# Turning the last block's normed rows on TensorE, pacing the Wv load, and queueing some turns a unit later

### What is the reference?

```python
# L0_attn_x: (2, 8192, 1024); causal attention with one head of width 1024, then a mixture of experts
def attn(x, W, b):
    q, k, v = split(x @ W + b, 3)
    logits = where(tril == 0, -9e15, q @ k.T / sqrt(1024))
    return softmax(logits) @ v

def moe(x):
    topw, topi = top_k(softmax(x @ router_w), 2)          # 2 of 8 experts
    routed = sum of topw * (silu(x @ w1[e]) @ w2[e]) over the two
    gate, up = split(x @ shared_gate_up, 2)
    shared = sigmoid(x @ shared_gate_w) * ((silu(gate) * up) @ shared_down)
    return routed + shared

x = x + attn(layernorm(x), ...)
x = x + moe(layernorm(x), ...)
```

### What was edited?

It does six things. The rows of block 7 are turned by `pe_turn` (eight TensorE transposes against a unit matrix, then one ScalarE copy) at units 68 and 69, four tiles in each, and no longer by eight DMA transposes; the unit matrix is loaded again, into `ident1`, at unit 67. Own tiles 2 and 3 are normed between the pieces of the first projection and no longer ahead of it. The third projection goes from unit 2 to unit 3. Fewer norm steps are emitted in the first two units (5 and 7, not 9 and 9), and 7, not 5, in those behind. Each of the eight parts of the Wv load waits for the scores of its own unit (9 to 16). The DMA turn of the second normed rows (`turn_xf`) is queued one unit later for tiles 0 to 11.

```diff
+    def norm_steps(jobs):
+        out_ = []
+        for i in range(len(jobs) + 1):
+            out_ += [lambda i=i: ln_stats(jobs[i])] if i < len(jobs) else []
+            out_ += [lambda i=i: ln_norm(jobs[i - 1], False)] if i > 0 else []
+        return out_
...
-    def pe_turn(jb, b, free):
-        PE.wait(jb["normed"], k_id0, free)
+    def pe_turn(jb, b, free, unit=ident0, k_unit=k_id0):
+        PE.wait(jb["normed"], k_unit, free)
...
-            out=jb["xt"], in_=bank_bf[b].rearrange("p (d n) -> p d n", d=8), func=AF.Identity), k)
+            out=jb["xt"], in_=bank_bf[b].rearrange("p (d n) -> p d n", d=8), func=AF.Identity), k,
+            *[f() for f in jb["xt_free"]])
...
-    for jb in second[3:]:
-        ln_stats(jb)
-        ln_norm(jb, True)
...
+            if d2 in between:
+                between[d2]()
...
-        xf_turned[t] = SP.dma(lambda e: e.dma_start_transpose(qt_cols(t), xf[f][:]), d_xf[f], a, k)
...
+    def turn_xf(t):
+
+        xf_turned[t] = SP.dma(lambda e: e.dma_start_transpose(qt_cols(t), xf[t % 2][:]), d_xf[t % 2], ret[t]["xf"],
+                              ret[t]["wv"])
...
-    project_at = [1, 2, 4, 5, 6, 7, 8]
+    project_at = [1, 3, 4, 5, 6, 7, 8]
...
+        retire_at.setdefault(x0 + (3 if t < 12 else 2), []).append((turn_xf, t))
...
-    project(0)
+    project(0, {1: lambda: ln_stats(own[2]), 2: lambda: ln_norm(own[2], True),
+                3: lambda: ln_stats(own[3]), 4: lambda: ln_norm(own[3], True)})
...
+        if x == first_of_block[NKB - 2] + 1:
+            k_id1 = SP.dma(lambda e: e.dma_start(out=ident1[:], in_=idenh), d_ident, block_done[NKB - 3])
+        for j in {68: [0, 1, 2, 3], 69: [4, 5, 6, 7]}.get(x, []):
+            i = ring_n[0] % 3
+            ring_n[0] += 1
+            ring_free[i] = pe_turn(kv[NKB - 1, j], 4 + i, ring_free[i], ident1, k_id1)
...
+            POOL.wait(qk_tok[x])
             k_wv[0] = POOL.dma(lambda e, w=w: e.dma_start(out=WV[:, w], in_=wvh[:, w]), d_wv, proj_done[7])
...
-                n = 9 if x < 2 else 5
+                n = 7 if x else 5
...
-                    steps = ln_steps([kv[NKB - 1, j] for j in range(8)])
+                    steps = norm_steps([kv[NKB - 1, j] for j in range(8)])
```

More of the change, by code:

```diff
@@ L311, in build_program @@
     XT_last = at("XT_last", 8192, BF16, 4096 * 6)
+    ident1, d_ident = at("ident1", 128, BF16, 131072), slots("ident", 1)[0]
     def xn_at(kb, j):
@@ L401, in build_program @@
     bank_bf = [v.bitcast(BF16) for v in bank]
-    def pe_turn(jb, b, free):
-        PE.wait(jb["normed"], k_id0, free)
+    def pe_turn(jb, b, free, unit=ident0, k_unit=k_id0):
+        PE.wait(jb["normed"], k_unit, free)
         for d in range(8):
             fn = lambda e, d=d: e.transpose(bank_bf[b][:, d * 128:d * 128 + 128],
-                                            jb["xn"][:, d * 128:d * 128 + 128], ident0[:])
+                                            jb["xn"][:, d * 128:d * 128 + 128], unit[:])
             if d < 7:
@@ L502, in build_program, with project @@
     sq_ready = {}
-    def project(p):
+    def project(p, between={}):
         if p == 0:
@@ L850, in build_program @@
     first_steps = ln_steps([own[t] for t in range(4, NT)])
[L851 to L854, removed]
-    project_at = [1, 2, 4, 5, 6, 7, 8]
+    last_steps = norm_steps([kv[1, j] for j in range(8)])
+    project_at = [1, 3, 4, 5, 6, 7, 8]
     steps = []
@@ L903, in build_program @@
             softmax(x)
-        for step, t in sorted(retire_at.get(x, []), key=lambda v: (retire_d, retire_c, retire_b, retire_a).index(v[0])):
+        for step, t in sorted(retire_at.get(x, []), key=lambda v: (retire_d, retire_c, retire_b, turn_xf, retire_a).index(v[0])):
             step(t)
@@ L981, in build_program @@
     ident = at("ident", 128, BF16, 208896)
-    d_xn, d_ident = slots("xn", 2)
+    d_xn = slots("xn", 1)[0]
     def load_rows(queue, ex, *after):
```

### Where does the old version spend its time?

The page is one execution under the profiler, slowest core; times in us unless marked ns, Lnnn a source line. Parts: engine busy times, 40 slices in busy tenths (PEclk is TensorE's granted clock), DMA queues, the critical chain, the costliest instruction groups (busy, mean ns, idle before and its releaser), DMA issues.

```text
span 1284.8 us, 18844 instructions; the slowest of 8 cores (1262.2 to 1284.8 us)
## 1 busy us (share of the span) xinstructions
PE 1137.4 (89%) x6360; PEld 579.4 (45%) x6360; DVE 580.6 (45%) x1276; ACT 464.2 (36%) x899; POOL 265.7 (21%) x439
## 2 busy tenths in 40 slices
PE   4978998789988989998875779799999999989896
PEld 1555763334433434443322324344665556655432
DVE  3556355256656656576573754411111111101386
ACT  1345435134444544546353535412322223222200
POOL 4310111010121022121130032250112221221241
PEclk9899999899999999999896989899999999999989
DMA  9865546657786786977789796498299999999988
GB/s 176 198 195 114 125 116 110 104 111 136 144 166 159 129 183 156 204 161 182 146 161 167 117 135 117 78 184 149 55 223 227 220 233 220 226 235 204 293 284 328
DMA packets 248028, 220.74 MB, mean 172 GB/s; under 512 B 186868, under 2 KB 193140, under 8 KB 247928
## 3 DMA queue, kind: packets, MB, share of 16 engines
q0 software_dynamic: 51888, 124.83, 45.2%
q1 hardware_dynamic: 196040, 94.65, 35.2%
HBM read 174.35 MB, written 47.19 MB: 172 GB/s over the span
## 4 chain that ended last, share of the span: by engine, by line
PE 52%; DMA 16%; DVE 12%; ACT 9%; issue 7%; SPq 2%; POOL 1%; DVEq 0%; another core or an unknown queue 0%; ACTq 0%; POOLq 0%
PE po L1186 10%; PE sp L1163 9%; PE po L643 9%; PE sp L828 7%; PE sp L580 6%; DMA PT<-P 5%; DMA gb<-Y,lohi 5%; PE po L522 4%; DVE per_unit L598 3%; PE po L704 3%; ACT P L610 2%; DMA WKT<-wkt 2%; DVE O L656 2%; SPq L289 1%; PE sp L992 1%
## 5 line engine op out<-in xcount | busy, mean ns | idle before, releaser
L643 PE MATMUL po<-XN,PT 128*128 128x512 bf16 x1064 | 253.9, 393 | 53.0 <-DMA PT<-P 38.0
L580 PE MATMUL sp<-XT,QT 128*128 128x512 bf16 x1064 | 243.7, 381 | 10.8 <-DMA XT<-XN 6.9
L643 PEld LDWEIGHTS po<-XN,PT 128*128 128x128 bf16 x1064 | 105.6, 101 | 193.7 <-issue 81.5
L580 PEld LDWEIGHTS sp<-XT,QT 128*128 128x128 bf16 x1064 | 102.2, 98 | 133.6 <-issue 17.3
L1199 DVE COPY ys<-po 128x1024 f32<-128x1024 f32 x35 | 42.9, 1225 | 222.6 <-PE po L1186 222.6
L828 PE MATMUL sp<-QT,WGU 128*128 128x512 bf16 x512 | 114.6, 384 | 8.4 <-DVE HB L843 8.4
L656 DVE SCALAR_TENSOR_TENSOR O<-O,per_unit,po 128x512 f32<-128x512 f32 x112 | 80.6, 742 | 52.3 <-PE po L643 50.0
L608 ACT ACTIVATE per_unit<-nm,s_q 128x1 f32<-128x1 f32 x72 | 21.2, 295 | 225.2 <-DVE nm L605 98.4
L1170 ACT ACTIVATE hT<-sp 128x640 bf16<-128x640 f32 x64 | 44.9, 704 | 115.2 <-PE sp L1163 111.4
L598 DVE TENSOR_REDUCE per_unit<-sp 128x1 f32<-128x1024 f32 (+1 forms) x72 | 83.5, 1160 | 2.0 <-DVE sp L596 0.5
L610 ACT ACTIVATE P<-sp,per_unit 128x1024 bf16<-128x1024 f32 (+1 forms) x72 | 76.8, 1067 | 14.3 <-DMA QT<-P 3.7
(11 more groups left out here) (162 smaller groups left out, 1368.8 us busy)
## 6 DMA issues: line engine op xcount, KB each, us to landing
Y<-ys SPq DMA_DIRECT2D x40, 512.0 KB, 8.2
O<-xkv POOLq DMA_DIRECT2D x68, 256.0 KB, 6.6
xs<-xkv POOLq DMA_DIRECT2D x56, 256.0 KB
xn<-G SPq DMA_DIRECT2D x8, 1280.0 KB, 19.6
xr<-xkv POOLq DMA_DIRECT2D x16, 512.0 KB, 4.8
W<-w1p POOLq DMA_DIRECT2D x32, 256.0 KB, 15.9
W<-w2p POOLq DMA_DIRECT2D x32, 256.0 KB, 17.9
SW<-w1p POOLq DMA_DIRECT2D x32, 256.0 KB, 22.8
```

The lines of the kernel that those rows point to most:

```text
L580: fn = lambda e, d=d, h=h: e.matmul(sp[j][:, h * 512:h * 512 + 512], QT[:, d * 2048 + t * 128:d * 2048 + t * 128 + 128], xt_of(kb)[:, h * ...
L643: fn = lambda e, c=c, h=h, i=i: e.matmul(ring[i], PT[p][:, c * 128:c * 128 + 128], xn_at(kb, c)[:, h * 512:h * 512 + 512], start=(c == 0), ...
```

### How long did it take before?

| | |
|---|---|
| Time, median of 3 runs | 1275.22 us (1270.70 to 1277.96) |
| The profiled execution's own time, and its span on the slowest core | 1286.34 us, 1284.8 us |
| TensorE busy | 1137.4 us (89%) |
| VectorE, ScalarE, GpSimd busy | 580.6, 464.2, 265.7 us |
| Attention units, 56 to 820 us of the span: TensorE busy, mean granted clock | 662.11 of 764 us, 0.95 of full |

### What was predicted before the run?

TensorE was taken as busy nearly all of the attention, so only gaps and slow matmuls behind them could be won. Gains of 5, 6 and 3 us with block 7 even sum to -14, 11 counted: 1264 us, between 1250 and 1276.

### Did it help?

The kernel now needs 0.89% less time.

The changed kernel took 1263.62 us in the median of its six runs (1259.62 to 1266.65). Against the kernel before on the same chips the ratio is 0.9911, 95% interval 0.9885 to 0.9936: about 11.3 us less (of 1273.6, the median of the runs of before that went with the experiments), between 8.2 and 14.6. In some executions, whatever the kernel, the cores of one die show a lower granted clock and the time is some per cent longer; all times and ratios here are of the others. The profiled execution took 1259.62 us, its slowest core 1258.2 us; the granted clocks of the eight cores are 0.964 to 0.973, where they were 0.960 to 0.967.

The account below looks back on a forecast made before the run.

Parts of the forecast that it names:

- four parts: First units 5 us, paced Wv load 6, later turns of tiles 0 to 11 3, block 7 even; sum -14 us.
- gaps that open again: A closing gap often opens as another wait in the same unit, so 11 of the 14 us were counted.
- the pacing of the Wv load: At 234 us, the 7.73 us wait for turned weights and slow matmuls behind it should mostly go; counted 6 us.
- The slow matmuls behind the main wait: Behind the wait at 234 us, 16 matmuls ran about 1.9 us over a full-clock 3.6; this should mostly go.
- The first units: Interleaving own tiles 2 and 3, fewer steps and moving the third projection win about half of 10.4 us: 5 us.
- three gaps: TensorE gaps in the first units ending on VectorE, 3.72, 2.93 and 3.77 us, each from norm work ahead of an eviction.
- Queueing the turns of normed rows later: Tiles 0 to 11: weights no longer stand behind rows not yet normed; queue stood 68.4 us, TensorE rarely saw it: 3.
- Block 7 on TensorE: Cost about 4.0 us of transposes and 8.2 of ScalarE copies, against eight transposes leaving the DMA queue; taken as even.
- half of tile 12's wait of 7.36 us: Wait at 757.8 us: perhaps half goes as eight transposes leave the DMA queue, with the slow matmuls behind it.
- this way to the slower side: Units 68 and 69: 8.2 us copies and 4.0 transposes on the path, early gains 5: 1282 us; slower by over 0.5%, 0.11.

### Why was the prediction right in its total, and wrong in its parts?

The forecast was 1264 us and the measured median 1263.6. That the total fits this closely is luck: two of four parts gave less than forecast, one gave more, and 3 us had been taken off the sum for gaps that open again.

The main cause is the pacing of the Wv load. With its waits taken out of the kernel after, the ratio to before went from 0.9911 to 0.9970, 7.5 of the 11.3 us, and the stretch in which the load falls from 94.1 back to 102.4 us, where before had 102.3; added alone to the kernel before, they made it 92.9; with the load left out of the kernel before it was 88.9. The whole time shows it less firmly from the other side: with the waits alone, the kernel before took 1268.38 and 1271.88 us in two runs, 2 to 5 us less. The mechanism that was forecast is the one seen: fewer bytes beside the turned weights. In the kernel before, on the slowest core of its profile, GpSimd issued seven of the eight parts between 212 and 221 us, and the SyncE queue, just then at the turned weights of one unit, took 9.65 us to hand over that transpose; on the same core of the kernel after it took 5.85, and 1.22 with no Wv at all. The size was forecast at 6 us, and the stretch gave 8.2. TensorE's wait for those weights went from 7.73 to 3.34 on that core, and a later one on turned weights, 2.83 us at 279 us, became 0.86, with the 16 matmuls behind it at 3.61 where they had taken 5.29. The slow matmuls behind the main wait, which were forecast to go too, stayed on this core, 6.38 us where they had taken 5.47; on six of the eight cores they ran in 3.61. The Trainium skill's page "DMA: Bandwidth & Descriptors", section "Issuing engines are not separate DMA queues", says that transfers from all issuing engines run on the same 16 DMA engines and interleave there. The traces agree with that: loads that GpSimd issued made SyncE's transposes slow. The same section calls the issuing time usually small beside the transfer; here it was 9.65 us with the load and 1.22 without, so beside a load the measurement decides otherwise.

The first units were forecast at 5 us, about half of three gaps. They gave 4.8 in the trace (the first projection, 12.5 to 7.7 us on the median core), and with these changes alone the kernel's ratio was 0.9936, which is 8.2 us with an interval from 4.1 to 12.4. But the reason holds for the first of the three steps only. The 4.8 us lie in the first projection, where only the norming of two tiles between its pieces acts; moving the third projection one unit later and dealing out fewer steps in the first units gave at most 1 us up to the eighth projection (115.4 to 115.6 us with them and without, on the median core), and the gap of 3.77 us was there again as 4.08 and 1.29. The three steps were not run one by one.

Queueing the turns of normed rows later was forecast at 3 us and gave none that the traces show. The step that failed was to count part of the queue's standing time as TensorE's. The queue stood 36.7 us less on these rows, but with the turns put back to their old unit the stretch that holds them took 394.7 us against 396.1, and TensorE's waits for turned weights from 300 to 650 us came to 6.6 us against 8.2. That kernel's ratio, 0.9942 (0.9900 to 0.9983), is 3.9 us above that of the kernel after but overlaps it, so a small gain is not ruled out. That TensorE, two units behind the softmax, was busy in any case when weights came earlier is argued and not shown.

Block 7 on TensorE was forecast as even, and that is the part that failed: it costs about 3 us. With its rows turned by DMA again the stretch from tile 11's product with Wv to the first gate and up product took 57.5 us, not 62.6; three kernels with the change have 61.3 to 62.6, five without it 56.5 to 58.3. Some 1.5 of these 4 to 5 us are won just ahead, between tile 10's product and tile 11's (10.9 to 11.1 us against 11.7 to 13.2), where the changed kernels emit fewer norm steps in a unit; that this is the reason was not tried. The time of the whole kernel agrees (ratio 0.9879) but its interval, 0.9794 to 0.9965, cannot show it. The gain that was counted against the cost, half of tile 12's wait of 7.36 us for its turn, was read from the one core with the longest: on the median core this wait was 3.3 us before, 3.1 with the DMA turns put back and 1.9 in the kernel after. The forecast had named this way to the slower side, TensorE waiting in order at units 68 and 69, but as the sum of copies and transposes, 12.2 us with nothing else lost. What the trace shows is another wait, for an eviction on VectorE: 7.8 to 8.9 us on every core of the three kernels with the change. The timeline of all engines of the kernel after, on the same core as above:

```profile
686.19 0.61 PE L414 MATMUL po<-ident,xs 128*128 128x128 bf16 x8
...
687.70 0.30 ACT L616 ACTIVATE per_unit<-nm,s_q 128x1 f32<-128x1 f32 x1 [3.83 <-DVE nm L613]
...
690.60 0.21 DVE L267 TENSOR_SCALAR mvr<-mvr 128x1 f32<-128x1 f32 x1 [2.99 <-ACT mvr L264]
...
692.73 0.21 DVE L267 TENSOR_SCALAR mvr<-mvr 128x1 f32<-128x1 f32 x1 [0.42 <-ACT mvr L264]
...
694.18 1.00 ACT L419 ACTIVATE XT_last<-po 128x1024 bf16<-128x1024 bf16 x1
...
694.37 1.38 DVE L664 SCALAR_TENSOR_TENSOR O<-O,per_unit,po 128x512 f32<-128x512 f32 x2
695.23 1.01 PE L414 MATMUL po<-ident,xs 128*128 128x128 bf16 x8 [8.43 <-DVE O L664]
```

The transposes of the second tile need a PSUM bank of the ring of three that the weighted sum of unit 66 still holds. Its matmuls had ended by 686.3 us, but its eviction (L664) stands in VectorE's queue behind the norm steps of the unit before, which wait in turn for ScalarE's small steps behind a softmax (L267, 2.99 us idle). With the DMA turns back, on the same core, this eviction began 3.7 us after its matmuls had ended, not 8.0, and TensorE stood 0.47 us; it then waited 4.31 us for the eviction of the next unit, which came 6.8 us late. The forecast counted the busy time of the new work, and not that four tiles in a row run through a ring of three banks and so wait for whatever evicts it. That this queue order is the whole of the loss was not tried by a run; that the loss lies in this part is shown. The Trainium skill's page "VectorE: DVE Perf Modes", section "The three transpose paths", puts a 128 by 128 transpose at 390 ns on TensorE and 1309 ns by DMA, and its rules prefer TensorE where PSUM can take the result. No run here has a single turn of 128 by 128 by DMA. Eight such turns in a row took TensorE 0.61 us, so the engine itself is as quick as that or quicker, yet the rule did not pay here: the transposes stood 8.4 us for a bank.

The parts as the stretches have them, 8.2 and 4.8 us won and 4.4 lost, make 8.6, and about 10 with the 1.5 won in front of tile 11's product; the measured 11.3 (8.2 to 14.6) holds this. What the rest is, if it is anything, stays open. The stretch to tile 11's product, 6.4 us shorter than in the one profile of before, does not show it: the kernels with only the first units changed and with only Wv paced lie as low there, 397.2 and 396.9 us, and that with block 7 turned by DMA lies at 401.3, with the later turns in place.

### What carries over to other kernels?

A large load that is needed only later should be dealt out in parts beside the work, as here one part to a unit, rather than issued as soon as its buffer is free: what it slows is the small transfer that TensorE waits for. Before work is moved to the busiest engine because it is cheap there, look at which PSUM banks it takes and which queue frees them; an eviction that may be late without harm becomes a gap as soon as something in TensorE's order needs its bank. A long standing time of a queue is worth nothing by itself: only the engine that waits at its far end can say what it costs.

### What was not expected of the hardware?

The handing over of one DMA transpose by the SyncE queue, 1.22 us as a rule, took 9.65 us on the slowest core of the profile before, and 7.4 to 12.0 on the eight cores, while GpSimd's seven parts of Wv were under way, 7.68 in the changed kernel with the pacing taken out, 5.85 with pacing, and 1.22 with no Wv: the load holds up the queue itself, so that turns behind it are late too, and not only the transfer.
